# The tail of a vision tower with an expert layer: its routing steps in another order, and an expert's second weights read in place by TensorE

**Trace summary.** One profiled execution on the slowest core, in us unless ns is written; L12 is line 12 of the kernel. 1 busy time (PEld: TensorE's weight loads), 2 busy tenths in 40 slices (PEclk: granted clock), 3 DMA queues, 4 the chain that ended last, 5 costly groups with the idle time before them and its releaser, 6 DMA issues. The chain is left out here.

```text
span 522.0 us, 9597 instructions; the slowest of 8 cores (513.6 to 522.0 us)
## 1 busy us (share of the span) xinstructions
PE 465.7 (89%) x3026; PEld 314.1 (60%) x3026; DVE 322.4 (62%) x710; ACT 281.7 (54%) x686; POOL 140.6 (27%) x265
## 2 busy tenths in 40 slices
PE   4999999999997999999999899999998954877993
PEld 2899999998743445445455445444553421866992
DVE  3585509187685767777687586785893331464562
ACT  5400100101463887768877778786678750863551
POOL 3030201201431511234222234121221052235453
PEclk9999999999998999999999999999999985898997
DMA  6962701133000233300335001339300015304210
GB/s 192 265 208 80 192 1 47 37 71 66 1 1 2 42 67 70 116 1 15 61 73 147 3 1 37 67 69 208 122 1 2 1 47 120 81 21 116 52 30 24
DMA packets 22851, 35.99 MB, mean 69 GB/s; under 512 B 6091, under 2 KB 17260, under 8 KB 22738
## 3 DMA queue, kind: packets, MB, share of 16 engines
q1 hardware_dynamic: 21394, 32.30, 26.3%
q0 software_dynamic: 1408, 3.09, 2.2%
HBM read 23.44 MB, written 6.30 MB: 57 GB/s over the span
## 5 line engine op out<-in xcount | busy, mean ns | idle before, releaser
L1141 DVE TENSOR_REDUCE rm<-ring 120x1 f32<-120x360 f32 x384 | 184.0, 525 | 61.5 <-PE ring L605 57.6
L941 ACT ACTIVATE P<-ring 120x360 f32<-120x360 f32 x384 | 152.0, 476 | 42.2 <-PE ring L605 41.5
L605 PE MATMUL ring<-big 96*120 96x360 bf16 (+1 forms) x384 | 100.1, 329 | 2.8 <-ACT P L941 1.8
L605 PE MATMUL ring<-stack_second 96*120 96x360 bf16 (+1 forms) x384 | 98.0, 330 | 3.8 <-ACT P L941 1.9
L605 PEld LDWEIGHTS ring<-stack_second 96*120 96x120 bf16 (+1 forms) x384 | 47.7, 132 | 50.9 <-issue 30.8
L605 PEld LDWEIGHTS ring<-big 96*120 96x120 bf16 (+1 forms) x384 | 48.8, 133 | 41.7 <-issue 23.8
L605 PE MATMUL O<-x_parts,wch 128*128 128x360 f32 x196 | 60.0, 368 | 0.0
L1388 POOL CAST rmp<-rm 120x6 bf16<-120x6 f32 x96 | 20.3, 211 | 132.5 <-DVE rm L1150 110.0
L605 PE MATMUL CV<-x_parts,wch 128*128 128x360 f32 x196 | 52.8, 345 | 0.0
L605 PE MATMUL O<-P,v_second 120*32 120x360 f32 x384 | 39.0, 478 | 3.1 <-ACT P L941 2.4
L973 ACT ACTIVATE P<-ring,b 128x120 f32<-128x120 f32 x104 | 29.0, 364 | 22.3 <-PE ring L605 14.9
(11 more groups left out here) (146 smaller groups left out, 563.6 us busy)
## 6 DMA issues: line engine op xcount, KB each, us to landing
raw<-x SPq DMA_DIRECT2D x8, 594.0 KB, 5.6
big<-parts SPq DMA_DIRECT2D x96, 45.0 KB, 2.1
stack_second<-parts SPq DMA_DIRECT2D x96, 45.0 KB, 2.1
w<-c_w SPq DMA_DIRECT2D x16, 256.0 KB, 5.3
tile_rows<-sorted_rows SPq DMA_DIRECT2D x5, 483.8 KB, 7.4
sorted_rows<-c_empty SPq DMA_DIRECT2D x1, 1935.0 KB, 18.7
raw<-x SPq DMA_DIRECT2D x3, 540.0 KB, 4.4
big<-w_conv SPq DMA_DIRECT2D x2, 640.0 KB, 9.6
```

The costliest lines, as they stand in the source:

```text
L605: return nc.tensor.matmul(out_ap, lhsT, rhs, start=start, stop=stop, skip_group_check=True, **kw)
L941: nc.scalar.activation(P[n % NP][:, j % 2, :], half(use)[0:KB, :], ACT.Exp, scale=SCALE).then_inc(read[slot(use)], 1)
L1141: nc.vector.tensor_reduce(rm[u % 2][:, n // 2, n % 2:n % 2 + 1], half(use)[0:KB, :], AX.X, ALU.max).then_inc(read[slot(use)], 1)
```

**Timings so far.**

| what | value |
|---|---|
| time, median of 3 runs | 523.72 us (520.96 to 524.06) |
| span of the profiled execution (slowest of 8 cores) | 522.0 us |
| spans of the 8 cores | 513.6 to 522.0 us |
| busy PE / DVE / ACT / POOL, whole span | 89% / 62% / 54% / 27% |
| 395 to 425 us (end of the attention): PE busy, granted clock | 26.27 of 30.00 us, 1.00 |
| 425 to 444 us (before the first tile): PE busy, granted clock | 5.98 of 19.00 us, 0.56 |
| 444 to 475 us (tiles beside the routing of group 1): PE busy, DVE busy | 25.28 and 17.19 of 31.00 us |
| 475 to 512 us (tiles): PE busy, DVE busy, granted clock | 32.78 and 21.42 of 37.00 us, 0.91 |

**Task.**

```python
h = _L0_tok_ref(x, W, b)                                  # (16, 720, 128)
h = h + _L0_attn_ref(_layernorm(h), qkv_w, qkv_b, out_w, out_b)
h = h + _L0_ffn_ref(_layernorm(h), ...)
# _L0_ffn_ref: x -> attention, then
h = _layernorm(x + o, ln1_g, ln1_b)
t = h.reshape(b * s, d)
probs = softmax(t @ gate_W + gate_b)
idx, gw = argmax(probs), max(probs)
hid = gelu(einsum('nd,edf->enf', t, W1) + b1[:, None, :])   # 128 -> 512
out_all = einsum('enf,efd->end', hid, W2) + b2[:, None, :]  # 512 -> 128
out = out_all of the token's own expert * gw
```

**Patch.** The tables give the steps of the last chain (layer 2, image 1) other positions: both `resid` move to the start of the last attention unit; the gate, choice, ranks and slots of the first half go one or more steps earlier, with the scatter of group 0 at -3; gate, choice, ranks and slots of the second half move ahead of the first tile or beside it (before: beside tiles 3 to 7). For the last unit VectorE, and no longer GpSimd, scales the attention's output (`scale_last`), and VectorE does the last normalisation (`normalise_last`). GpSimd writes the token numbers at the start of the last unit (`number_rows`). `w2_tile` and its copy are dropped: TensorE loads the expert's number into a register of its own, and the four matmuls of `down` read `w2` at an address from that register. VectorE loads its numbers two tiles ahead of the weights they are for and copies only the first weights; the first two of those copies stand inside the scaling of the last unit.

```diff
@@ -208,10 +208,10 @@
     {"out.0": (-2, 0), "mean.0": (-1, 1), "var.0": (0, 1), "out.1": (2, 0), "mean.1": (3, 0), "var.1": (3, 1),
      "tokens.0": (5, 0), "tokens.1": (6, 1), "resid.0": (1, 0), "resid.1": (1, 1), "gate.0": (6, 0),
      "gate.1": (8, 0)},
-    {"out.0": (-10, 1), "mean.0": (-9, 1), "var.0": (-8, 1), "tokens.0": (-6, 1), "gate.0": (-5, 1),
-     "rank.0": (-4, 1), "resid.0": (-5, 0), "out.1": (0, 0), "mean.1": (1, 0), "var.1": (4, 1), "resid.1": (2, 1),
-     "tokens.1": (6, 1), "gate.1": (7, 0), "rank.1": (8, 1), "move.0": (1, 1), "move.1": (2, 1), "move.2": (5, 1),
-     "move.3": (10, 0), "move.4": (13, 1), "move.5": (17, 0), "move.6": (19, 0), "move.7": (21, 1)},
+    {"resid.0": (-12, 1), "resid.1": (-11, 0), "out.0": (-10, 1), "mean.0": (-9, 1), "var.0": (-8, 1),
+     "gate.0": (-6, 1), "tokens.0": (-5, 0), "rank.0": (-5, 1), "out.1": (0, 0), "mean.1": (0, 1), "var.1": (1, 0),
+     "gate.1": (1, 1), "move.0": (2, 0), "move.1": (2, 1), "tokens.1": (3, 0), "rank.1": (3, 1), "move.2": (6, 0),
+     "move.3": (10, 0), "move.4": (13, 1), "move.5": (16, 0), "move.6": (18, 0), "move.7": (21, 1)},
 )
 DVE_AT = (
     {"centre.0": (0, 1), "centre.1": (1, 0), "q.0": (3, 1), "qp.0": (4, 0), "k.0": (4, 1), "kp.0": (4, 1),
@@ -219,9 +219,9 @@
     {"add.0": (-2, 0), "centre.0": (-1, 1), "add.1": (2, 1), "centre.1": (3, 0), "v.0": (6, 1), "v.1": (12, 1)},
     {"add.0": (-2, 1), "centre.0": (-1, 1), "add.1": (2, 0), "centre.1": (3, 0), "tokens.0": (5, 0),
      "tokens.1": (6, 1), "resid.0": (1, 0), "resid.1": (1, 1), "choose.0": (6, 0), "choose.1": (10, 0)},
-    {"add.0": (-10, 1), "centre.0": (-7, 0), "resid.0": (-6, 1), "tokens.0": (-7, 1), "choose.0": (-3, 0),
-     "place.0": (-1, 1), "assign.0": (1, 0), "add.1": (2, 0), "centre.1": (2, 0), "resid.1": (2, 1),
-     "tokens.1": (6, 0), "choose.1": (7, 1), "place.1": (9, 1), "assign.1": (10, 1)},
+    {"resid.0": (-12, 1), "resid.1": (-11, 0), "add.0": (-10, 1), "centre.0": (-9, 1), "choose.0": (-6, 1),
+     "tokens.0": (-5, 0), "place.0": (-5, 1), "assign.0": (-4, 1), "add.1": (0, 0), "centre.1": (0, 1),
+     "normalise.1": (1, 0), "choose.1": (1, 1), "tokens.1": (3, 0), "place.1": (3, 1), "assign.1": (4, 1)},
 )
 ACT_AT = (
     {"inverse.0": (2, 1), "inverse.1": (3, 1), "high.0": (5, 0), "middle.0": (5, 1), "high.1": (6, 0),
@@ -230,11 +230,11 @@
      "q.1": (5, 0), "k.1": (6, 0), "high.1": (6, 0), "middle.1": (6, 1)},
     {"inverse.0": (0, 1), "tokens.0": (2, 1), "inverse.1": (4, 0), "tokens.1": (5, 1), "exp.0": (6, 0),
      "exp.1": (11, 1)},
-    {"inverse.0": (-8, 1), "tokens.0": (-7, 1), "exp.0": (-4, 0), "inverse.1": (4, 1), "tokens.1": (5, 1),
-     "exp.1": (7, 0), "load.0": (0, 0), "load.1": (1, 0), "load.2": (1, 0), "load.3": (11, 1), "load.4": (13, 0),
-     "load.5": (16, 1), "load.6": (18, 0), "load.7": (21, 1), "moved.0": (1, 0), "moved.1": (2, 1),
-     "moved.2": (5, 1), "moved.3": (9, 1), "moved.4": (15, 0), "moved.5": (16, 1), "moved.6": (19, 1),
-     "moved.7": (23, 0)},
+    {"inverse.0": (-8, 1), "tokens.0": (-7, 1), "exp.0": (-6, 1), "load.0": (0, 0), "load.1": (0, 1),
+     "inverse.1": (1, 0), "tokens.1": (1, 1), "moved.0": (2, 0), "exp.1": (2, 0), "moved.1": (2, 1),
+     "load.2": (5, 0), "moved.2": (6, 0), "load.3": (9, 1), "moved.3": (10, 0), "load.4": (12, 0),
+     "moved.4": (13, 1), "load.5": (15, 0), "moved.5": (16, 0), "load.6": (17, 0), "moved.6": (18, 0),
+     "load.7": (20, 0), "moved.7": (21, 1)},
 )
 POOL_AT = (
     {"normalise.0": (0, 1), "normalise.1": (2, 1), "rest.0": (5, 0), "low.0": (6, 0), "rest.1": (5, 0),
@@ -242,8 +242,9 @@
     {"normalise.0": (-2, 0), "rest.0": (3, 0), "low.0": (3, 1), "normalise.1": (3, 0), "rest.1": (6, 0),
      "low.1": (7, 1)},
     {"normalise.0": (0, 1), "normalise.1": (4, 0)},
-    {"normalise.0": (-9, 0), "normalise.1": (3, 1), "scatter.0": (-2, 0), "scatter.1": (10, 0)},
+    {"number.0": (-12, 0), "normalise.0": (-9, 0), "scatter.0": (-3, 0), "scatter.1": (4, 0)},
 )
+DVE_SCALES = UNITS - 1
 TILE_START = 3
 
 
@@ -446,7 +447,6 @@
 
         P = [halves(t[0:KB, :]) for t in P_all]
 
-        w2_tile = [t[:, 0:FF].rearrange("p (f n) -> p f n", f=FB) for t in P_all[0:2]]
         hid = [t[:, 0:FB * SLOTS].rearrange("p (f n) -> p f n", f=FB) for t in P_all[2:4]]
 
         def x_part(hf, part):
@@ -515,7 +515,7 @@
         resid_put, tokens_put = ([sem(f"{name}_put{c}") for c in range(2 * B)] for name in ("resid", "tokens"))
         scattered = [sem(f"scattered{g}") for g in range(len(TILES_OF))]
         tiles_in = [sem(f"tiles_in{k}") for k in range(len(LOAD_TILES))]
-        w1_picked, w2_picked, biased = sem("w1_picked"), sem("w2_picked"), sem("biased")
+        w1_picked, biased = sem("w1_picked"), sem("biased")
         stored = [sem(f"stored{n}") for n in range(Y_ROWS)]
         held = {nc.vector.engine: sem("held_vector"), nc.gpsimd.engine: sem("held_gpsimd")}
 
@@ -795,10 +795,20 @@
                 pe.wait_ge(read[slot(f"up{g}.{t}")], filled(f"up{g}.{t}"))
                 free(use)
                 dst = bank(use)[0:SLOTS, 0:C]
-                pe.wait_ge(w2_picked, n + 1)
+                if n == 0:
+                    pe.wait_ge(late_loaded, LATE_LOADED)
                 for f in range(FB):
-                    last = mm(dst, hid[n % 2][:, f, :], w2_tile[n % 2][:, f, :], start=(f == 0), stop=(f == FB - 1))
+                    last = mm(dst, hid[n % 2][:, f, :], w2[:, bass.ds(picked[g, t] * FB + f, 1), :],
+                              start=(f == 0), stop=(f == FB - 1))
                 last.then_inc(full[slot(use)], 1)
+
+            picked = {}
+
+            def load_expert(g, t):
+
+                if t == 0:
+                    pe.wait_ge(place_step[g], EXPERT_STEP)
+                picked[g, t] = nc.tensor.value_load(expert[g][:, t:t + 1], min_val=0, max_val=E - 1)
 
             def warm_up():
 
@@ -879,6 +889,8 @@
                 for lag, stage in enumerate((up, down)):
                     if tile_at(g - lag):
                         stage(*tile_at(g - lag))
+                    if lag == 0 and tile_at(g):
+                        load_expert(*tile_at(g))
                 for place in range(2):
                     chain_steps(*tail_step(g), place)
 
@@ -1154,6 +1166,17 @@
                 hold(dve)
                 nc.vector.stream_shuffle(sums[:], o_sb[:], [HD + r % HD for r in range(32)]).then_inc(sums_ready, 1)
 
+            def scale_last(g):
+
+                (_, _, qh), k, p = unit(DVE_SCALES), DVE_SCALES * NG + g, DVE_SCALES // 2 - 1
+                dve.wait_ge(inverse_ready, k + 1)
+                dve.wait_ge(full["CV"], filled(f"out{p // B + 1}.{p % B}.{qh}"))
+                nc.vector.tensor_tensor(on[g][:, cols(qh)], o_sb[:], sums[:], ALU.mult).then_inc(on_ready, 1)
+
+            def normalise_last(l, i, hf):
+                dve.wait_ge(rstd_ready, chain_no(i, l) * 2 + hf + 1)
+                nc.vector.tensor_tensor(nx[i][:, cols(hf)], xc[:, cols(hf)], sq[:, cols(hf)], ALU.mult).then_inc(n_ready, 1)
+
             def add_out(l, i, hf):
                 use, a = f"out{l}.{i}.{hf}", l - 1
                 dst, residual = ((h1, hc), (nx, nx))[a]
@@ -1250,23 +1273,21 @@
 
             picked = {}
 
-            def pick_weights(g, t):
+            def load_expert(g, t):
+
+                if t == 0:
+                    dve.wait_ge(place_step[g], EXPERT_STEP)
+                picked[g, t] = nc.vector.value_load(expert[g][:, t:t + 1], min_val=0, max_val=E - 1)
+
+            def pick_first(g, t):
 
                 n = tile_no(g, t)
                 if n == 0:
                     dve.wait_ge(late_loaded, LATE_LOADED)
-                    dve.wait_ge(pv_done, 2 * UNITS * STEPS)
-                if t == 0:
-                    dve.wait_ge(place_step[g], EXPERT_STEP)
-                picked[g, t] = nc.vector.value_load(expert[g][:, t:t + 1], min_val=0, max_val=E - 1)
                 if n >= 2:
                     use = "up{}.{}".format(*tile_of(n - 2))
                     dve.wait_ge(full[slot(use)], filled(use))
                 nc.vector.tensor_copy(w1_tile[:, n % 2:n % 2 + 1, :], w1[:, bass.ds(picked[g, t], 1), :]).then_inc(w1_picked, 1)
-                if n >= 2:
-                    use = "down{}.{}".format(*tile_of(n - 2))
-                    dve.wait_ge(full[slot(use)], filled(use))
-                nc.vector.tensor_copy(w2_tile[n % 2], w2[:, bass.ds(picked[g, t] * FB, FB), :]).then_inc(w2_picked, 1)
 
             def weigh(g, t):
 
@@ -1318,6 +1339,8 @@
                         values(l, i, n)
                     elif step in PIECES:
                         turn(i, step, n)
+                    elif step == "normalise":
+                        normalise_last(l, i, n)
                     elif step in ("tokens", "resid"):
                         put_rows(i, step, n)
                     elif step == "choose":
@@ -1339,17 +1362,24 @@
                         spread_sums(u - 1, 1)
                     if s == NB + 1:
```

(33 more changed lines are left out.)

**Predicted.** The prediction took the tail's chain of waits through TensorE, VectorE and GpSimd, the last 97 us, as the bound: first `up` 442.3 + tiles 54 + end 11.4 = 507.7 us, with 1.7 us profile difference say 509 us, between 502 and 518.

**Effect.** The edit saved 1.0% of the run time.

| | before | after |
|---|---|---|
| time, median of 6 runs each | 523.18 us | 517.75 us |
| ratio, 95% interval | | 0.9896 (0.9849 to 0.9943) |
| profiled execution: time, span of its slowest core | 523.72, 522.0 us (core 0) | 514.68, 512.9 us (core 3) |
| spans of cores 0 to 3 in it | 516.0 to 522.0 us | 509.3 to 512.9 us |
| spans of cores 4 to 7 in it | 513.6 to 515.6 us | 503.9 to 506.5 us |

The account below looks back on a forecast made before the run.

Parts of the forecast that it names:

- The out-projection 7 us earlier: After the attention's end: scaling the last attention output on VectorE instead of GpSimd takes some 7 us off the out-projection.
- The first tile bound by the scatters and their loads, at 442.3 us: Ahead of the tile loop: scatters, about 3 us earlier, and their loads bound the first `up`, 2.5 us earlier at 442.3 us.
- 25 intervals between tiles in 54 us: First `up` to last: 25 intervals fall from 65.8 us to 54 us, without the second weights' copy and routing among tiles.
- the 8 us on top of TensorE's own pace: Among the tiles: moves, ScalarE's register loads and a low clock at times add some 8 us to 46.0 us.
- the 1.84 us of the sum: Late tiles: one interval of 1.84 us (506.44 to 508.28) taken as TensorE's own pace, 46.0 us for all intervals.
- The last tile to the end, 11.4 us: From the last `up` to the kernel's end: 11.4 us (510.59 to 522.0) stay as before.
- The profile's distance to the time, 1.7 us: Whole kernel: difference of 1.7 us between the median time and the profiled span, added to 507.7 us.
- The feared 1.2 us a tile for the register on TensorE: Tiles, rival: register load and four addresses stop TensorE's queue some 1.2 us each, 530 us; slower by over 1%: 0.08.

**Why the prediction was right in its direction and wrong in its size.**

The change brought 523.18 to 517.75 us, a ratio of 0.9896, where 509 us was forecast. The main cause of the gain: with the new order and the reading in place together, VectorE no longer sets the pace of the tiles, and TensorE takes one every 1.76 us late in the tail, instead of 2.07 us. The main cause of what is missing: while GpSimd scatters the token rows, TensorE's semaphore updates come 2 to 5 us late on four of the eight cores (0 to 3 here, called disturbed below; 4 to 7 have none of it), and the disturbed cores set the time. On the slowest core the late updates cost 3.4 us ahead of the out-projection and 3.9 us among the tiles, measured against the mean of cores 4 to 7. With all twelve scatters left out the kernel took 0.973 (0.9688 to 0.9771) of the time before, and no core waited for a late update. That this is just the size that was forecast is partly luck: some 3 us of it came without late updates, 1.0 us from GpSimd's shorter closing DRAIN and 1.8 us from tiles that were shorter even than those of cores 4 to 7 with the change.

- **The out-projection 7 us earlier, by the scaling on VectorE instead of behind GpSimd's nine scatters: right on four cores.** From the end of attention to the out-projection it was 9.9 us before; it is 3.0 us on cores 4 to 7, and 3.7 to 6.3 us on the disturbed ones.
- **The first tile bound by the scatters and their loads, at 442.3 us: the wrong cause, and 1.5 us too early on the slowest core.** Out-projection to first tile took 9.6 us before and takes 14 us after, and still 13.1 to 14.2 us with the scatters left out; so it is not they that bound it but what stands ahead of it in the program, the chain of layer norm, gate and choice that the change put there. TensorE goes through that chain at 0.57 of its clock (423 to 444 us), near the lower of its levels of 1.2 and 2.4 GHz: the out-projection takes 2.77 us there and 1.48 us inside the attention. Cores 4 to 7 began their tiles at 439.3 to 440.8 us, earlier than forecast, and the slowest at 443.81 us, behind the 3.4 us that the late updates cost it.
- **25 intervals between tiles in 54 us: right on four cores, 3.7 us too little on the others.** On cores 4 to 7 they took 53.8 us on average, on the slowest core 57.7 us. This is the step that failed: the 8 us on top of TensorE's own pace held moves, register loads and a low clock, but no standstill behind late updates. On the slowest core the three intervals from the fifth tile on took 5.76, 3.53 and 3.07 us, where core 4 needed 1.77, 1.76 and 1.76 us: TensorE stood still for 3.83 us and then ran at half its clock, with 2.04 us instead of 1.05 us for the first matmuls of a tile. The trace of before had shown such waits on its slowest core, on ScalarE and on VectorE ('remote' stands for a releaser that the profile cannot name), just while and after GpSimd issued the last three scatters (471.3 to 475.1 us):

  ```profile
  477.42 1.12 ACT L973 ACTIVATE P<-ring,b 128x120 f32<-128x120 f32 x4 [3.66 <-remote]
  ```

  ```profile
  479.00 0.43 DVE L1269 COPY P<-w 128x512 f32 x1 [2.65 <-remote]
  ```

  The change only moves those scatters, and so keeps the waits: before it the tiles of cores 0 to 3 took 3.2 us longer than those of cores 4 to 7, and 3.9 us after it. That the 54 us fit cores 4 to 7 is in part luck: TensorE's own pace is 1.76 us and not the 1.84 us of the sum, so 44.0 us and not 46.0, and the rest there is 9.8 us and not 8.
- **The last tile to the end, 11.4 us: right**, on every core.
- **The profile's distance to the time, 1.7 us: too little.** It is 4.9 us (517.75 against a span of 512.9 us), as the profiled execution after was the shortest one, 514.68 us. So of the 8.4 us that the sum lacks, 1.5 us lie at the first tile, 3.7 us among the tiles and 3.2 us here. In five executions with the change the slowest core was a disturbed one each time (core 3 three times, core 1 twice), with spans of 512.9 to 518.8 us, while cores 4 to 7 stayed at 501.7 to 508.4 us. With the scatters left out three executions lay between 506.55 and 508.29 us. That late updates made the longer executions longer fits this, but no trace of them shows it.
- **The feared 1.2 us a tile for the register on TensorE did not come.** TensorE's load of an expert's number takes 0.31 us (median of 26) and runs while its matmuls run; the eight matmuls of `down` take 1.04 us with an address from the register as with the weights at a fixed place, and the intervals are 1.76 us.

A new cost that the forecast did not have: the first nine scatters now start 5.5 us ahead of the attention's end (2.7 us before), beside its last steps, and there the late updates hold up ScalarE's copy of the attention's output, by 4.41 us of waiting on the slowest core. With the new order alone (the copy of the second weights put back) that copy waited up to 10.04 us on one core. With those nine scatters left out all eight cores start the out-projection after 3.0 us, and the kernel took 0.9847 (0.9792 to 0.9902) of the time before.

The two parts gain only together. The reading in place alone took 0.9986 (0.9952 to 1.0021) of the time before, the new order alone 1.0001 (0.9963 to 1.0039). On the four cores without late updates the tiles, from the first to the last, took 61.6 us before, 59.2 us with the reading in place, 60.4 us with the new order, 53.8 us with both. In the old order the intervals beside the routing stayed as long as 4.03 us even with the reading in place, and with the copy kept VectorE's own round of 2.0 us sets the pace; only with both does TensorE, late in the tail, go from tile to tile without a wait. That VectorE's register load is not the key was shown: put right ahead of its copy again, it lengthened the late intervals to 1.95 us on average but the tiles of those four cores by only 1.2 us, and the kernel's time stayed at 0.9896 (0.9861 to 0.993). How the rest of the gain splits between the routing at the first tiles and VectorE's rounds was not taken apart.

The Trainium skill, in "TensorE: Matmul & The Clock Gate" (The cost: per-tile semaphore tail), says that the increments of matmuls are writes to one register and follow one another, some 26 ns for each. The traces give other times, and they decide: on core 4 two matmuls of the attention's end that finish 0.01 us apart have their updates 0.06 us apart, and on core 3 four updates of the attention's end lie 1.5 us apart while the scatters run, which the runs tie to the scatters without showing by which path.

**What to carry to other kernels.**

Make the sum for the slowest core of the chip, not for a good stretch of one core: waits that only some cores have, marked with a releaser that the profile cannot name, are a term of it, and what runs beside them tells whether they will move with the change or go with it. Before a burst of indirect DMAs is moved forward, look which short signals between engines would then run beside it. Where two engines hold each other up in turn, taking one step out may gain nothing until the other one's queue is cleared too; try the parts together before one is dropped.

**What the runs showed of the hardware.**

- While GpSimd's indirect scatters of rows to DRAM (120 rows of 1,032 bytes each) are under way, semaphore updates of TensorE arrive 2 to 5 us late (once 9 us) on the four cores of one half of the chip, on one chip cores 0 to 3, on another cores 4 to 7. The waits followed the last three scatters when they were put six places later in the program, and were gone with all scatters left out. The 26 indirect stores of 120 rows of 512 bytes, one behind each tile, brought no such wait. Why one half only, and whether the recording of the trace has a part in it, stays open.
- GpSimd's closing DRAIN took 3.17 us in a program with 38 indirect DMAs, 2.44 us with 29 and 2.19 us with 26, some 0.08 us for each, on all eight cores.
- A matmul operand at an address from a register costs TensorE nothing that shows: the eight matmuls of `down` take 1.04 us with it as without. Its register load took 0.31 us and ran beside matmuls; the rows are those of the loads of experts' numbers, with min, median and max in ns:

```profile
L1280 DVEq TENSOR_LOAD <-expert x26: 299/306/548, 418.4 to 498.8; - x26
...
L811 PEldq TENSOR_LOAD <-expert x26: 299/308/491, 443.1 to 501.4; - x26
```

  The Trainium skill gives about 600 ns as the floor of a `tensor_load` ("DMA: Bandwidth & Descriptors", Latency and other measured facts). These rows, loads of one number from SBUF, are half of that, and they decide.
